# A fused four-layer kernel: the third layer's tail and the last norm interleaved tile by tile, norms centred by one product, and the last router's tokens placed in two halves in fixed row regions

**Profile.** How to read it: one execution, slowest core, us unless ns; L and a number is a source line. 1 busy time by engine, 2 the same in 40 slices (tenths; PEclk the granted TensorE clock), 3 DMA queues, 4 the chain that set the end, 5 groups by cost and what they waited for, 6 DMA issues and landing times.

```text
span 836.8 us, 12583 instructions
## 1 busy us (share of the span) xinstructions
PE 732.0 (87%) x4447; PEld 448.3 (54%) x4447; DVE 430.6 (51%) x1095; ACT 322.0 (38%) x659; POOL 211.1 (25%) x249
## 2 busy tenths in 40 slices
PE   5999899897899999999999988969999968609993
PEld 2443676343344444554677645747777636509992
DVE  3777453345421211443688623826766666607883
ACT  5342334434532333313566655432323564402220
POOL 0275000774200000001000001632232202754552
PEclk9999999998999999999999987979999999859996
DMA  9997001152035220003363017685667000112224
GB/s 348 424 214 157 7 26 38 45 47 10 22 74 106 51 57 13 25 15 70 63 112 61 4 51 327 173 191 101 129 119 125 27 26 6 56 54 59 79 72 156
DMA packets 83725, 78.26 MB, mean 94 GB/s; under 512 B 8482, under 2 KB 78011, under 8 KB 82769
## 3 DMA queue, kind: packets, MB, share of 16 engines
q1 hardware_dynamic: 77968, 67.51, 32.7%
q0 software_dynamic: 5696, 9.96, 5.5%
HBM read 52.89 MB, written 26.12 MB: 94 GB/s over the span
## 4 chain that ended last, share of the span: by engine, by line
PE 66%; DMA 8%; ACT 6%; DVE 6%; issue 5%; POOL 4%; SPq 4%; DVEq 1%; POOLq 0%; ACTq 0%
PE ps L1574 13%; DMA work<-xg 6%; SPq L2204 4%; PE ps L1216 3%; PE ps L869 3%; POOL xg L731 3%; PE ps L884 3%; PE ps L885 3%; PE ps L1683 2%; PE ps L995 2%; PE ps L981 2%; PE ps L983 2%; PE ps L539 2%; PE ps L1610 2%; PE ps L1658 2%
## 5 line engine op out<-in xcount | busy, mean ns | idle before, releaser
L1574 PE MATMUL ps<-work,wb 128*128 128x512 f32 x256 | 112.3, 593 | 0.0
L731 POOL DMA_INDIRECT xg<-work,slots x80 | 82.8, 1035 | 79.3 <-DVE work L655 32.2
L1574 PEld LDWEIGHTS ps<-work,wb 128*128 128x128 f32 x256 | 47.7, 190 | 55.9 <-issue 55.8
L1799 ACT ACTIVATE work<-ps,cols 128x512 f32<-128x512 f32 x32 | 22.0, 687 | 94.3 <-PE ps L1574 94.3
L2417 ACT ACTIVATE work<-ps,work 128x128 f32<-128x128 f32 x96 | 27.4, 369 | 77.2 <-PE ps L2301 77.2
L742 POOL DMA_INDIRECT work<-yg,slots x32 | 32.3, 1010 | 79.6 <-DMA yg<-work 70.1
L2492 DVE TENSOR_TENSOR work<-ps,wb 128x512 f32<-128x512 f32 x64 | 42.0, 683 | 11.5 <-PE ps L2324 11.3
L1216 PE MATMUL ps<-work 128*128 128x128 f32 x312 | 45.5, 292 | 2.0 <-DVE work L1262 1.5
L1201 POOL DMA_INDIRECT yg<-work x39 | 38.0, 973 | 36.1 <-DVE work L1278 20.3
L1834 ACT ACTIVATE work<-ps 128x1024 f32<-128x1024 f32 x32 | 32.8, 1023 | 34.5 <-PE ps L1658 34.3
L2765 POOL MEMSET work<- 11x4096 bf16 x1 | 3.5, 3504 | 161.4 <-ACT work L1363 161.4
(11 more groups left out here) (339 smaller groups left out, 1629.2 us busy)
## 6 DMA issues: line engine op xcount, KB each, us to landing
wa<-in_w SPq DMA_DIRECT2D x1, 7680.0 KB, 22.0
wa<-in_w SPq DMA_DIRECT2D x1, 6144.0 KB, 19.1
work<-parts_k SPq DMA_DIRECT2D x30, 192.0 KB
work<-parts_r SPq DMA_DIRECT2D x24, 192.0 KB
wa<-parts_q SPq DMA_DIRECT2D x18, 192.0 KB
wa<-parts_k SPq DMA_DIRECT2D x18, 192.0 KB
parts_k<-work SPq DMA_DIRECT2D x24, 128.0 KB, 2.4
wb<-in_w SPq DMA_DIRECT2D x1, 2816.0 KB, 26.4
```

What stands on the lines that cost most here:

```text
L731: eng.indirect_dma_start(xg[L], bass.IndirectOffsetOnAxis(ap=slots[:, k, t:t + 1], axis=0), rows, None, bounds_check=SLOTS[L] - 1, oob_is_ ...
L1574: mm = eng.matmul(bank(H_BANK[o]), tern[nm][:, k * 512 + o * P:k * 512 + (o + 1) * P], src[k], start=(k == 0), stop=(k == 3))
```

**Starting point.**

- median of 3 runs: 841.47 us (835.37 to 842.82)
- profiled execution: 838.6 us, its span 836.8 us
- PE busy: 732.0 us, 87%
- DVE busy: 430.6 us, 51%
- ACT busy: 322.0 us, 38%
- POOL busy: 211.1 us, 25%
- DMA: 78.26 MB

**Task.**

```python
def _layernorm(x, axis=-1, eps=1e-05):
    m = jnp.mean(x, axis=axis, keepdims=True)
    v = jnp.var(x, axis=axis, keepdims=True)
    return (x - m) / jnp.sqrt(v + eps)
# third layer, end of attention: y normed by groups of 8 channels, then
y = y.reshape(Bs, Ts, C) * ln_g + ln_b
y = y * g
return y @ w_o.T
# last layer, experts: logits = xn @ w_gate, the two best of 8 experts for each token,
# weights by a softmax over the two; each expert is silu(x @ w1) * (x @ w3) @ w2
```

**Patch.** Norm: the table `less` is the identity less 1/128, so that one product gives the centred tile in PSUM. ScalarE squares from there and VectorE multiplies from there; VectorE's subtraction is gone.

Third layer's tail: the gate of the expert rows moves from ScalarE (16 small operations) to GpSimd (4 large ones), and TensorE, ScalarE and VectorE go from the output projection into the last norm tile by tile. Two meetings go.

Last router: tokens 0 to 7 and 8 to 15 of each partition are placed apart. Expert e's rows begin at row 2,048 e, so that a place needs no totals. The DRAM table grows from 42 to 129 tiles of 128 rows, and it is cleared after the first layer's gather and no longer at the start. A table of tile rows is made after the attention, and each of the 39 loads reads its row from it into a register.

```diff
+    t["less"] = np.eye(P) - 1.0 / P
+    t["first_row"] = np.tile(np.arange(E) * N - 1, (P, 1))
...
             def square(i):
-                eng.wait_ge(dv.sem, dv.at(f"centred{i}"))
-                eng.activation(tile(ln_sq, i), tile(xn, i), ACT.Square).then_inc(st.sem, 1)
+                eng.wait_ge(pe.sem, pe.at(f"cen{i}"))
+                eng.activation(tile(ln_sq, i), bank(i), ACT.Square).then_inc(st.sem, 1)
...
-        SLOTS = {0: E * CAP, 2: (NTILES[2] + 3) * P, 3: (NTILES[3] + 3) * P}
+        SLOTS = {0: E * CAP, 2: (NTILES[2] + 3) * P, 3: ROW_TILES * P}
...
+        TAIL2 = ["n0", "g0", "n1", "g1", "x0", "n2", "g2", "x1", "b0", "n3", "g3", "x2", "b1", "x3", "b2", "b3"]
...
+            for i in range(NT):
+                lot = GOT[2][:, i * T:(i + 1) * T].rearrange("p (a d) -> p a d", d=P)
+                gate = Q["w1"][:, 4 * i:4 * i + 4].rearrange("p (a o) -> p a o", o=1).broadcast_to([P, 4, P])
+                eng.wait_ge(back2[i], 16)
+                eng.tensor_tensor(lot, lot, gate, ALU.mult).then_inc(s["b2_pool"].sem, 1)
...
+            project(0)
+            project(1)
+            turn_rows(0)
+            project(2)
+            turn_rows(1)
+            centred(0)
+            project(3)
+            turn_rows(2)
+            centred(1)
+            var(0)
+            turn_rows(3)
+            centred(2)
+            var(1)
+            centred(3)
+            var(2)
+            var(3)
...
-            r_pe_tokens(3, eng)
+            r_pe_tokens(3, eng, range(3))
             for n, nm in enumerate(U3):
-                if n == 8:
-                    r_pe_counts(3, eng, COUNT_BANK)
+                if n == 2:
+                    r_pe_tokens(3, eng, range(3, 6))
+                    r3_pe_counts(eng, 0)
                 p3_pe(eng, nm)
+            r3_pe_counts(eng, 1)
...
             for n, nm in enumerate(U3):
-                if n == 8:
-                    r3_act_e2(eng)
+                if n == 4:
+                    r3_act_e2(eng, 0)
                 p3_act(eng, nm)
+            r3_act_e2(eng, 1)
...
         def l3_dve(eng):
-            r_dve(3, eng)
+            r3_dve_half(eng, 0)
+            r3_dve_half(eng, 1)
             for b in range(B + 2):
...
+            r3_dve_tiles(eng)
             meet("dve", eng)
...
+        def scatter3(eng):
+            dv, ac = s["r3_dve"], s["r3_act"]
+            eng.wait_ge(zeroed[3], 16 * ZEROS[3])
+            for h in range(2):
+                eng.wait_ge(ac.sem, ac.at(f"c{3 * h + 2}"))
+                for k in range(2):
+                    eng.wait_ge(dv.sem, dv.at(f"g{k + 1}_{h}"))
+                    eng.wait_ge(dv.sem, dv.at(f"w{k + 1}t_{h}"))
+                    for t in range(h * HALF, (h + 1) * HALF):
+                        eng.indirect_dma_start(xg[3], bass.IndirectOffsetOnAxis(ap=slots[:, k, t:t + 1], axis=0),
+                                               xt[3][k][:, t, :], None, bounds_check=SLOTS[3] - 1,
+                                               oob_is_err=False).then_inc(scattered[3], 16)
...
         def x3_sync(eng):
             rd = s["x3_ready"]
+            eng.wait_ge(s["r3_dve"].sem, s["r3_dve"].at("rtab"))
             eng.wait_ge(scattered[3], 16 * NTOK * CH[3])
             for m in range(M3):
+                row = eng.value_load(rtab[0:1, m:m + 1], min_val=0, max_val=ROW_TILES - 1)
                 if m >= 4:
                     eng.wait_ge(rd.sem, rd.at(f"r{m - 4}"))
-                eng.dma_start(x_in[3][m % 4], xg[3][m * P:(m + 1) * P, :]).then_inc(x3_loaded[m % 4], 16)
+                eng.dma_start(x_in[3][m % 4], xg[3][bass.ds(row * P, P), :]).then_inc(x3_loaded[m % 4], 16)
...
             clear(2, eng)
-            clear(3, eng)
             ef0_sync(eng)
+            eng.wait_ge(got0[NT - 1], 16 * 8)
+            clear3(eng)
             c1_sync(eng)
...
-            ln_pe(3, eng)
             l3_pe(eng)
```

More of the change, by code:

```diff
@@ L165, in build @@
         for L in range(4):
-            steps(f"ln{L}_pe", ["mean0", "mean1", "var0", "mean2", "var1", "mean3", "var2", "var3"], 1,
+            steps(f"ln{L}_pe", ["cen0", "cen1", "var0", "cen2", "var1", "cen3", "var2", "var3"], 1,
                   f"ln{L-1}_pe" if L else None)
-            steps(f"ln{L}_dve", ["centred0", "centred1", "centred2", "normed0", "centred3", "normed1", "normed2",
-                                 "normed3"], 1, f"ln{L-1}_dve" if L else None)
+            steps(f"ln{L}_dve", [f"normed{i}" for i in range(NT)], 1, f"ln{L-1}_dve" if L else None)
             steps(f"ln{L}_act", ["sq0", "sq1", "log0", "rstd0", "sq2", "log1", "rstd1", "sq3", "log2", "rstd2",
@@ L178, in ln_pe, with centred @@
             st, ac = s[f"ln{L}_pe"], s[f"ln{L}_act"]
-            def mean(i):
-                eng.matmul(bank(i), tab("ones_d"), tile(x, i), start=True, stop=True).then_inc(st.sem, 1)
+            def centred(i):
+                eng.matmul(bank(i), tab("less"), tile(x, i), start=True, stop=True).then_inc(st.sem, 1)
             def var(i):
@@ L503, in build, with half_names @@
         experts = ["cmp", "cnt", "min", "pl", "pk", "etab"]
+        HALF = NTOK // 2
+        def half_names(h):
+            first = best1 + best2 + ["sel", "d"]
+            then = where + ["base"] * h + ["s1", "f1", "f1b", "g1", "den", "w1", "w2", "w1t", "w2t",
+                                           "s2", "f2", "f2b", "g2"]
+            begin, middle = ([f"x{g}" for g in range(3)], [f"x{g}" for g in range(3, 6)]) if h == 0 else ([], [])
+            return begin + [f"{n}_{h}" for n in first] + middle + [f"{n}_{h}" for n in then]
+        tiles_ = ["sum", "sp", "nt", "end", "room", "cmp", "cnt", "rm", "rs", "ra", "rt", "rtab", "min", "pl", "pk",
+                  "etab"]
         DVE_R = {
@@ L530, in r_pe_counts, with r_pe_tokens, r3_pe_counts @@
             eng.matmul(ps[:, k, P:2 * P], onesb, selb[:, :], start=True, stop=True).then_inc(st.sem, 1)
-        def r_pe_tokens(L, eng):
-            st, dv, ac = s[f"r{L}_pe"], s[f"r{L}_dve"], s[f"r{L}_act"]
+        def r_pe_tokens(L, eng, gs):
+            st, dv = s[f"r{L}_pe"], s["ln3_dve"]
             at = COL_AT[f"ident{L}"][0]
             rw = cols[:, at:at + TW]
-            for g in range(6):
-                for n, t in enumerate(group(g)):
-                    mm = eng.matmul(ps[:, g, n * TW:(n + 1) * TW], xn[:, t * P:(t + 1) * P], rw,
+            for g in gs:
+                if L == 3:
+                    eng.wait_ge(dv.sem, dv.at(f"normed{group(L, g)[-1] // 4}"))
+                for n, t in enumerate(group(L, g)):
+                    mm = eng.matmul(ps[:, TOKEN_BANK[L][g], n * TW:(n + 1) * TW], xn[:, t * P:(t + 1) * P], rw,
                                     start=True, stop=True)
                 mm.then_inc(st.sem, 1)
+        def r3_pe_counts(eng, h):
+            st, dv, ln = s["r3_pe"], s["r3_dve"], s["ln3_dve"]
+            n, half = P // 2, selb[:, h * (P // 2):(h + 1) * (P // 2)]
+            if h == 0:
+                eng.wait_ge(ln.sem, ln.at(f"normed{NT - 1}"))
+            eng.wait_ge(dv.sem, dv.at(f"sel_{h}"))
+            eng.matmul(ps[:, COUNT3_BANK, 2 * h * n:(2 * h + 1) * n], upto, half, start=True, stop=True)
+            eng.matmul(ps[:, COUNT3_BANK, (2 * h + 1) * n:(2 * h + 2) * n], onesb, half, start=True, stop=True)\
+               .then_inc(st.sem, 1)
         def r_act(L, eng):
@@ L715, in r_dve, with half_of, by_expert, total @@
             assert L == 0 or n[0] == st.per, (L, n[0], st.per)
+        def half_of(ap, h):
+            return ap[:, h * (P // 2):(h + 1) * (P // 2)]
+        def by_expert(ap):
+            return ap.rearrange("p (e t) -> p e t", t=HALF)
+        def total(h):
+            return by_expert(half_of(inc[:, 0, :], h))[:, :, HALF - 1:HALF].rearrange("p e o -> p (e o)")
+        def r3_dve_half(eng, h):
+            st, pe, ac = s["r3_dve"], s["r3_pe"], s["r3_act"]
+            ts = slice(h * HALF, (h + 1) * HALF)
+            r = {m: R[m][:, ts, :] for m in R}
+            q = {m: Q[m][:, ts] for m in Q}
+            def every(ap):
+                return ap.rearrange("p (t o) -> p t o", o=1).broadcast_to([P, HALF, E])
+            def each(ap):
+                return ap.rearrange("p (o e) -> p o e", o=1).broadcast_to([P, HALF, E])
+            def did(ins, name):
+                ins.then_inc(st.sem, 1)
+                eng.wait_ge(st.sem, st.at(f"{name}_{h}"))
+            def logits(g):
+                n, a = len(group(3, g)), group(3, g)[0]
+                eng.wait_ge(pe.sem, pe.at(f"t{g}"))
+                v = ps[:, TOKEN_BANK[3][g], 0:n * TW].rearrange("p (t c) -> p t c", c=TW)
+                eng.tensor_copy(R["lg"][:, a:a + n, :], v[:, :, P:TW]).then_inc(st.sem, 1)
+            def best(lg, names, m, oh):
+                did(eng.tensor_reduce(q[m], lg, AX_X, ALU.max), names[0])
+                did(eng.tensor_tensor(r["eq"], lg, every(q[m]), ALU.is_equal), names[1])
```

(110 more changed lines are left out.)

162 lines of the change are left out of this document (79 added, 83 removed).

**Effect.** Run time went down by 1.4%.

The changed kernel takes 827.57 us (median; 823.44 to 831.65), against 840.48 us (835.37 to 842.82) for the kernel before in the same comparison: ratio 0.9858, 95% interval 0.9818 to 0.9899. By the ratio that is 840.48 x 0.0142 = 11.9 us less (8.5 to 15.3 by its interval); the two medians lie 12.9 us apart. The profiled execution took 824.48 us, its span is 822.5 us.

A forecast was written before the change was run, and what follows sets the result against it. The prediction took one chain to bound the kernel: tail, meeting and norm, router, 32 scatters, then experts. Its terms, 15.5 + 3 + 1 - 1.5 = 18 us sooner, gave 823 us, range 815 to 832.

The forecast's parts named there:

- First scatter 15.5 us sooner: Last router: the first of 32 indirect scatters starts near 692 us instead of 707.43, 15.5 us sooner.
- From the first token product to the first scatter: Last router: 18.3 us before, put at 12 us with half the products first, half-width operations and no totals.
- The first token product was to come 9 us sooner: Last router: token products can start near 680 us, against 689.17 before.
- x is still complete near 678: Third layer's tail: VectorE is full already, so x is complete no sooner than before (677.54 us).
- The last tile was to need about 4 us more: Last norm: product, square, product, two activations and a multiply after x, so all is normed near 682 us.
- The absolute times: Tail and last router: x complete near 678 us, token products near 680, first scatter near 692.
- Three norms, 3 us: The other three norms each lose a 0.69 us subtraction and its handoff, about 1 us each.
- Early clears gone, 1 us: Kernel start: the clears beside the first scatter go, 1 us gained.
- Register loads, 1.5 us lost: Before the first expert tile: the register loads cost about 1.5 us.
- The sum: Whole kernel: 15.5 + 3 + 1 - 1.5 = 18 us gained.
- The way to slower: Expert tiles: 2.3 us register loads pace 38 steps, adding 38 us, 861 us; slower by over 1%: chance 0.04.
- the rival's price: Expert tiles: 38 us added if a load with its register took 2.3 us against tiles every 1.31 us.

**Why the prediction was right, and which of its terms missed.**

The forecast was 823 us, 18 us less, within 815 to 832, and faster by over 1% with a chance of 0.90. Measured: 827.57 us, 11.9 us less by the ratio. The direction, the range and the mechanism held. The forecast gain was half as large again as the measured one.

**The main cause** is the first scatter's start. The 32 scatters are a chain of fixed length (39.64 us from first to last start before, 39.90 after), and the experts wait for the last. With the change the first scatter starts 31.71 us after the third layer's tail begins, 43.35 before: 11.64 us. Made to wait until both halves of the tokens had their places, the changed kernel started it at 41.00 us and took 839.64 us instead of 827.57, back within about a quarter per cent of the kernel before (0.9974, 0.9940 to 1.0008). With the tail and the norms alone the kernel took 830.67 us (0.9863), with the new placement alone 838.52 us (0.9953); in their traces the stretch from the tail's start to the end shrank by 5.37 and 4.55 us, in the full change by 9.55.

**Term by term:**

- *First scatter 15.5 us sooner.* Measured 11.64. It was made of two parts. From the first token product to the first scatter, 12 us were forecast and 11.53 measured (18.26 before): right in size, with one cause unnamed. The first half of the token products took 2.02 us where half of the old 5.45 us was reckoned: TensorE had idled for 2.40 us at a meeting before the old ones and ran them at a granted clock of 0.72, and now it has no idle time there and runs them at 1.00. The first token product was to come 9 us sooner and came 4.9 us sooner (20.18 us after the tail's start instead of 25.09). This is the step that failed, in two places.
  - "x is still complete near 678", 13.5 us after the tail's start. It took 16.21. GpSimd's gate products, 4.92 us of them, ran beside VectorE's operations on two SBUF tiles, and these took up to 1.44 us instead of 0.75. With the gate back on ScalarE they took 0.75 each and x was complete after 14.66 us. The remaining 1.2 us are an interleaving cost that this run kept: VectorE's last sum waited 1.31 us for the last transposes, which stand in TensorE's order behind other tiles' products.
  - The last tile was to need about 4 us more, and the token products were to start 2 us after x was complete. It took 6.34 us (675.57 to 681.91) and 3.97 us. The forecast counted the last tile's own operations. But ScalarE worked from 676.60 to 681.19 without a gap, and beside the last tile's square, logarithm and exponential (0.58, 0.67 and 0.72 us) it had the logarithms and exponentials of the two tiles before it in that time. On TensorE the token products stand behind all products of the norm; the first half of them ended at 681.56. On VectorE the router's first copy stands behind the last tile's multiply, and this is where the chain to the first scatter runs:

```profile
676.60 0.69 ACT L2644 ACTIVATE work<-ps,epst 128x512 f32<-128x512 f32 x1 [0.23 <-PE ps L2575]
...
679.14 0.72 ACT L2647 ACTIVATE work<-work,epst 128x512 f32<-128x512 f32 x1
679.76 0.67 ACT L2644 ACTIVATE work<-ps,epst 128x512 f32<-128x512 f32 x1
680.47 0.72 ACT L2647 ACTIVATE work<-work,epst 128x512 f32<-128x512 f32 x1
681.22 0.69 DVE L2745 TENSOR_TENSOR xn<-ps,work 128x512 f32<-128x512 f32 x1 [0.64 <-ACT work L2647]
...
681.83 0.34 DVE L765 COPY work<-ps 128x24 f32<-128x24 f32 x3
```

- *The absolute times.* The trace has x complete at 675.57, the first token product at 679.54 and the first scatter at 691.07, where 678, 680 and 692 were forecast. That is luck: this trace reached the tail's start at 659.36, 4.72 us ahead of the kernel before, and the six experiments' traces at 662.06 to 665.77.
- *Three norms, 3 us.* Not shown. All four norms centred by a product, alone, gave 5.2 us by the ratio (2.1 to 8.4), but in the traces only the last norm was shorter by about what was reckoned (10.36 us against 11.44). The first three took 0.8 us less together, as a mean of six traces with the new form and two with the old: the second took 12.4 us either way, at a granted clock of 0.76 to 0.86 with the new form and 0.87 to 0.88 with the old. What lowers the clock there stays open.
- *Early clears gone, 1 us.* Measured 0: the first layer's scatters took 42.36 us from first to last start before and 42.38 after. No measured row stood behind this term.
- *Register loads, 1.5 us lost.* Measured 1.89 us more from the last scatter to the first expert product; with the first four loads ahead of the wait, 1.70 of it came back. The 1.5 us, too, were an estimate without a row behind it.
- *The sum.* 11.64 - 0.26 - 1.89 + 0.06 = 9.55 us from the tail's start on, where 14 were forecast. The times gave 11.9 (8.5 to 15.3), and 4 us were forecast for the norms and clears ahead of the tail. The tail's start lay between 659.4 and 665.8 us in eight traces, at 662.9 on average with the new norm (six) and 664.9 with the old (two), so what the layers ahead of it gave isn't settled.

**The way to slower** was a register load that paces the expert tiles. It didn't happen: the stores of the 39 tiles came every 1.61 us before (759.92 to 821.14) and every 1.63 us after (744.89 to 806.87), and 81.31 us of experts became 81.25. The forecast had put the pace at 1.31 us by counting 38 steps up to a line of the chain that wasn't the last tile's; the chain had left TensorE for GpSimd's stores by then, and TensorE's last tile came near 815. So the rival's price was set too high: at 1.61 us a tile, a load of 2.3 us would have cost 38 x 0.69 = 26 us and not 38. The forecast itself didn't use it.

**What to carry to other kernels.**

Where a chain of issues of fixed length (here 32 scatters, 1.28 us apart) stands between two stages, look for what lets the first one start early, and split the work ahead of it so that the rest is done while the chain runs. When two tails are interleaved, read the order of each engine for what the next stage's first piece stands behind (here TensorE's, ScalarE's and VectorE's), and count elementwise work moved to GpSimd against VectorE's operations on two SBUF tiles in the same stretch. When a meeting goes, look at the granted clock of the products behind it: part of their old time may be the clock. A value that a transfer needs in a register can be loaded ahead of the wait that the transfer has; here that gave 1.70 us in the trace, too little to tell in the times.

**What the runs showed of the hardware.**

- VectorE's `scalar_tensor_tensor` on 128x512 f32 with both tiles in SBUF took 1.32 to 1.44 us, three times in one stretch (1.32 to 1.53 in the four traces with that tail), while GpSimd multiplied 128x512 f32 tiles in SBUF (1,259 ns each), and 0.75 us otherwise. With one operand in PSUM an operation beside them took 0.67 to 0.69 us as ever.
- A register load from SBUF on the engine that issues the DMAs cost 0.67 us for the first one on the chain (0.48 + 0.19) and 0.4 to 0.5 us for the next ones, so that loads of rows were issued 1.1 to 1.2 us apart.
- The last router's 32 token products took 5.45 us at a granted clock of 0.72 behind a meeting at which TensorE idled for 2.40 us, and 3.87 us at 1.00 where no idle time stood before them.
- The granted clock differs from one execution of the same kernel to the next, and from one kernel to the other in layers whose work is the same: of eight traces, the first layer's 32 token products took 3.94 us in five, 5.33, 5.62 and 6.85 us in the others. One profiled pair can show or hide several us that a change hasn't made; here 4.7 us lay before the point where the change mostly acts.
